# A fused decoder layer on one core: paired 64-row scores, a step projection run twice, and new engine orders

## What was changed

- Scores. Before, `q` is copied out as four masked 256-column parts for each half of a chunk, and each tile has eight matmuls of 128 rows by 64 weight columns, in pairs that fill the two halves of the output partitions. After, two masked copies of `q` are made for the whole chunk, side by side for each sequence, so that the weights are 64 rows by 128 columns; a tile has four matmuls, in pairs of the upper and the lower 64 rows, each of the pair into a bank of its own. The order of the rows in `probs` changes with it, and `values` picks them accordingly.
- The query projection is one matmul of 512 columns, not two of 256.
- The context is loaded twice into one doubled tile, and a value projection is one matmul with 128 weight columns, not two with 64.
- The step projection. Before: fp32, from a copy of the step rows. After: the step rows and their rounding rest lie with B in `bc`, the weights (with `b_dt` in rows of their own) are prepared once in a rounded form, and each half is one pass in the split format. It is run twice: ScalarE reads the first result for the absolute value alone, and VectorE reads the second for the maximum with 0 (the ReLU copy on ScalarE is gone).
- `make_du` is one instruction over both halves.
- `x_tok` is loaded straight into `x1`; several small tiles move into parameter columns that are free after the setup.
- The orders of all engines' steps in the steady iteration are new, iterations 0 and 1 have orders of their own, and the setup steps are reordered.

The core of the diff (the new orders left out):

```diff
-    for g in range(2):
-        for s in range(2):
-            q = qm[:, 2 * u + g, (t % 2) * P + s * SEQ:(t % 2) * P + (s + 1) * SEQ]
-            k = km[:, :, t * P + s * SEQ:t * P + (s + 1) * SEQ]
-            mm = pe.matmul(a_bank(name)[s * SEQ:(s + 1) * SEQ, g * 256:(g + 1) * 256],
-                           q, k, start=True, stop=True)
-    mm.then_inc(a_filled, 1)
+    for s in range(2):
+        b = 2 * t + s
+        for u in range(2):
+            rows = slice(64 * u, 64 * u + 64)
+            mm = pe.matmul(a_bank(f"sc{t}{u}")[:, s * 256:(s + 1) * 256], qm[rows, b * P:(b + 1) * P],
+                           km[rows, :, b * SEQ:(b + 1) * SEQ], start=True, stop=True)
+            if s == 1:
+                mm.then_inc(a_filled, 1)
...
-def q_part(A, half, g):
-    act.activation(qm[:, g, :], a_bank(f"q{half}")[:, 0:256], ACT.Identity,
-                   scale=qscale[:, 2 * g:2 * g + 1], bias=qscale[:, 2 * g + 1:2 * g + 2])\
+def q_part(A, g):
+    act.activation(qm[:].rearrange("p (b g t) -> p b g t", b=NB, g=2)[:, :, g, :],
+                   a_bank("q")[:].rearrange("p (b t) -> p b t", b=NB), ACT.Identity,
                    scale=qscale[:, 2 * g:2 * g + 1], bias=qscale[:, 2 * g + 1:2 * g + 2])\
...
-    for r in range(2):
-        mm = pe.matmul(a_bank(name)[r * SEQ:(r + 1) * SEQ, k * P:(k + 1) * P],
-                       ctxs[:, b * SEQ:(b + 1) * SEQ], pc("wv"), start=True, stop=True)
+    mm = pe.matmul(a_bank(name)[:, k * P:(k + 1) * P], ctxs[:, b].rearrange("p r t -> p (r t)"),
+                   pc("wv"), start=True, stop=True)
...
-def dt_proj(it, F, h):
-    pe.matmul(f_ps[:], pc("w_dt_rows", h * P, (h + 1) * P), att_cols, start=True, stop=True)
+def dt_proj(it, F, q, h, again):
+    pe.matmul(f_ps[:], w_dt_r[:, h * P:(h + 1) * P], bc[:, q, :], start=True, stop=True)
...
-    act.activation((du if k else dt)[:, p, h, :], f_ps[:], ACT.Abs if k else ACT.Relu,
-                   bias=pc("b_dt", h, h + 1)).then_inc(sp_parts, 1)
+    act.activation(du[:, p, h, :], f_ps[:], ACT.Abs).then_inc(sp_abs, 1)
...
-    dve.tensor_tensor(dt[:, p, h, :], dt[:, p, h, :], du[:, p, h, :], ALU.add).then_inc(dt_done, 1)
+    dve.wait_ge(f_filled, f_count(F, f"dr{h}"))
+    dve.scalar_tensor_tensor(dt[:, p, h, :], f_ps[:], 0.0, du[:, p, h, :], ALU.max, ALU.add)\
+        .then_inc(dt_done, 1)
-def make_du(F, p, h):
-    dve.tensor_tensor(du[:, p, h, :], dt[:, p, h, :], xc[:, p, h, :], ALU.mult).then_inc(du_done, 1)
+def make_du(F, p):
+    dve.tensor_tensor(du[:, p], dt[:, p], xc[:, p], ALU.mult).then_inc(du_done, 2)
...
-           "z0", "z1", "h17", "h19", "h21", "h23"]
-ODD_AFTER_OTHER = [1, 9, 17]
+           "z0", "z1", "h17", "h19", "dr0", "dr1", "h21", "h23"]
+ODD_AFTER_OTHER = [1, 9, 17, 21]
```

More of the change, by code:

```diff
@@ L363, in iteration @@
                     load_c(F, p, 3)
+                if A is not None:
+                    load_xtok(A)
             for it in range(min(START.values()), CHUNKS + max(START.values())):
@@ L377, in _ @@
             pe.wait_ge(par_in, 16)
-            pe.matmul(f_ps[:, 0:D], pc("bv").to_broadcast([P, P]), pc("wo"), start=True, stop=False)
-            pe.matmul(f_ps[:, 0:D], ones_row, pc("bo_row", rows=1), start=False, stop=True)\
+            pe.matmul(y_ps[:, 0:D], pc("bv").to_broadcast([P, P]), pc("wo"), start=True, stop=False)
+            pe.matmul(y_ps[:, 0:D], ones_row, pc("bo_row", rows=1), start=False, stop=True)\
                 .then_inc(setup["pe"], 1)
+            pe.wait_ge(spread_step, 8)
+            pe.matmul(f_ps[:, 0:E_IN], spread[:, 0], pc("w_dt_rows"), start=True, stop=False)
+            pe.matmul(f_ps[:, 0:P], spread[:, 1], ident, start=False, stop=False)
+            pe.matmul(f_ps[:, P:E_IN], spread[:, 2], ident, start=False, stop=True).then_inc(setup["pe"], 1)
             def hidden(it, c, u):
@@ L566, in x_proj @@
                     mm.then_inc(f_filled, 1)
-            def dt_proj(it, F, h):
[L569 to L573, removed]
+            def dt_proj(it, F, q, h, again):
+                wait_bank_read(pe, it, f"dr{h}" if again else f"dt{h}")
+                if not again and h == 0:
+                    pe.wait_ge(split_done, at(F, 2, 2))
+                pe.matmul(f_ps[:], w_dt_r[:, h * P:(h + 1) * P], bc[:, q, :], start=True, stop=True).then_inc(f_filled, 1)
             def broadcast_b(S, q, n):
@@ L722, in iteration @@
-                if A is not None:
-                    scores(it, A, 2, 1)
-                    scores(it, A, 3, 0)
-                if M is not None:
-                    hidden(it, M, 15)
-                if A is not None:
-                    scores(it, A, 3, 1)
-                if S is not None:
-                    broadcast_b(S, 1 - p, 11)
-                if M is not None:
-                    project(M, 2, 0)
-                if A is not None:
-                    probs_transposed(it, A, 2, 0)
@@ L991, in iteration @@
                     if X is not None:
+                        x_copy(X, 1 - p, 0)
+                        x_silu(X, 1 - p, 0)
                         x_copy(X, 1 - p, 1)
+                        x_silu(X, 1 - p, 1)
+                elif isinstance(it, int) and it == 1:
+                    if F is not None:
+                        c_copy(F)
+                    if S is not None:
+                        step_decay(S, 1 - p, 3, 0)
+                        step_decay(S, 1 - p, 3, 1)
+                    if F is not None:
+                        softplus_abs(F, p, 0)
+                        skip_term(F, A, p, 0)
+                    if S is not None:
+                        step_decay(S, 1 - p, 4, 0)
+                    if F is not None:
+                        skip_term(F, A, p, 1)
+                        softplus_abs(F, p, 1)
+                    if S is not None:
+                        step_decay(S, 1 - p, 4, 1)
+                        step_decay(S, 1 - p, 5, 0)
+                        step_decay(S, 1 - p, 5, 1)
+                        step_decay(S, 1 - p, 6, 0)
+                        step_decay(S, 1 - p, 6, 1)
+                        step_decay(S, 1 - p, 7, 0)
+                    if F is not None:
+                        softplus_exp(F, p, 0)
+                    if S is not None:
+                        step_decay(S, 1 - p, 7, 1)
+                    if F is not None:
+                        softplus_exp(F, p, 1)
+                    if S is not None:
+                        step_decay(S, 1 - p, 8, 0)
+                        step_decay(S, 1 - p, 8, 1)
+                        step_decay(S, 1 - p, 9, 0)
+                        step_decay(S, 1 - p, 9, 1)
+                        step_decay(S, 1 - p, 10, 0)
+                        step_decay(S, 1 - p, 10, 1)
+                        step_decay(S, 1 - p, 11, 0)
+                        step_decay(S, 1 - p, 11, 1)
+                        step_decay(S, 1 - p, 12, 0)
+                        step_decay(S, 1 - p, 12, 1)
+                        step_decay(S, 1 - p, 13, 0)
+                    if F is not None:
+                        softplus_ln(F, p, 0)
+                    if S is not None:
+                        z_copy(S, 0)
+                        step_decay(S, 1 - p, 13, 1)
+                        step_decay(S, 1 - p, 14, 0)
+                        step_decay(S, 1 - p, 14, 1)
+                        step_decay(S, 1 - p, 15, 0)
+                    if F is not None:
+                        softplus_ln(F, p, 1)
+                    if S is not None:
+                        z_copy(S, 1)
+                        z_silu(S, 0)
+                        step_decay(S, 1 - p, 15, 1)
+                    if F is not None:
+                        step_decay(F, p, 0, 0)
+                        step_decay(F, p, 0, 1)
+                        step_decay(F, p, 1, 0)
+                    if X is not None:
+                        x_copy(X, 1 - p, 0)
+                        x_copy(X, 1 - p, 1)
+                    if F is not None:
+                        step_decay(F, p, 1, 1)
+                        step_decay(F, p, 2, 0)
+                    if X is not None:
@@ L993, in iteration @@
                         x_silu(X, 1 - p, 0)
+                    if S is not None:
+                        z_silu(S, 1)
+                    if X is not None:
                         x_silu(X, 1 - p, 1)
+                    if F is not None:
+                        step_decay(F, p, 2, 1)
                 else:
@@ L1154, in iteration @@
                         softplus_ln(F, p, 0)
+                    if O is not None:
+                        ln_scale(O, 2, acc[:, p], 3)
+                    if F is not None:
                         softplus_ln(F, p, 1)
@@ L1500, in iteration @@
-                if S is not None:
-                    scan_input(S, 1 - p, 14)
-                if A is not None:
-                    normalise(A, 3, F)
-                if S is not None:
-                    scan(S, 14)
-                if M is not None:
```

(173 more changed lines are left out.)

945 lines of the change are left out of this document (482 added, 463 removed).

## The computation

```python
x = layernorm(x + mamba(x))          # selective scan, 256 channels, 16 states
x = layernorm(x + cross_attn(x, c))  # 16 heads of 8, keys and values from c
x = layernorm(x + moe(x))            # 8 experts, hidden 512, top 2

# mamba, the part that the change touches
x_dbl = x_conv @ W_xp.T              # 8 step rows, 16 rows of B, 16 of C
dt = softplus(dt_lo @ W_dt.T + b_dt)
h_t = exp(dt_t * A) * h_(t-1) + dt_t * B_t * x_conv_t
y_t = sum over n of h_t[n] * C_t[n]

# cross attention
scores = q @ k.T / sqrt(8); probs = softmax(scores); attn = probs @ v
```

## Baseline

| | before |
|---|---|
| median of 3 runs | 1758.2 us (1757.12 to 1758.22) |
| profiled execution, its own time | 1758.14 us |
| its span in the trace | 1756.4 us |
| busy over the span: PE (TensorE matmul) | 1600.7 us, 91% |
| PEld (weight load, overlaps PE) | 1206.0 us, 69% |
| DVE (VectorE) | 1504.0 us, 86% |
| ACT (ScalarE) | 1510.0 us, 86% |
| POOL (GpSimd) | 1346.4 us, 77% |
| mean granted clock of TensorE | 0.962 of full speed |

### Profiler output for the unedited kernel

One profiled execution on the slowest core, in us unless ns is written; L12 is line 12 of the kernel. 1 busy time (PEld: TensorE's weight loads), 2 busy tenths in 40 slices (PEclk: granted clock), 3 DMA queues, 4 the chain that ended last, 5 costly groups with the idle time before them and its releaser, 6 DMA issues.

```text
span 1756.4 us, 32093 instructions
## 1 busy us (share of the span) xinstructions
PE 1600.7 (91%) x11432; PEld 1206.0 (69%) x11432; DVE 1504.0 (86%) x2284; ACT 1510.0 (86%) x2313; POOL 1346.4 (77%) x743
## 2 busy tenths in 40 slices
PE   6467589999999999999999999999999998999997
PEld 2134367777777777777777777777777776777876
DVE  6899999999989898898989899898989999994321
ACT  5556589999999999999999999999999998987652
POOL 1999888797979789697978879796978978893000
PEclk9567899999999999999999999999999999999999
DMA  4212011121111111121211112111112111110000
GB/s 167 67 37 85 30 61 55 50 67 44 61 45 52 52 62 62 44 61 44 67 32 66 57 52 70 40 62 49 62 36 62 61 50 61 43 55 1 7 1 13
DMA packets 47194, 91.88 MB, mean 52 GB/s; under 512 B 5424, under 2 KB 5424, under 8 KB 46768
## 3 DMA queue, kind: packets, MB, share of 16 engines
q1 hardware_dynamic: 47024, 89.66, 15.6%
HBM read 84.92 MB, written 4.72 MB: 51 GB/s over the span
## 4 chain that ended last, share of the span: by engine, by line
ACT 33%; PE 31%; DVE 15%; issue 13%; POOL 7%; ACTq 0%; DVEq 0%; POOLq 0%
PE y_ps L400 10%; ACT hid L843 6%; ACT decay L834 5%; DVE state L1354 4%; ACT L834 4%; ACT L843 4%; DVE in_ps L1347 4%; POOL state L1544 4%; PE a_ps L425 3%; POOL ysum L1553 3%; DVE du L1397 3%; PE a_ps L549 3%; PE h_ps L390 3%; PE h_ps L392 2%; ACT x L849 2%
## 5 line engine op out<-in xcount | busy, mean ns | idle before, releaser
L1544 POOL TENSOR_TENSOR state<-state,c_all 128x1024 f32<-128x1024 f32 x256 | 629.4, 2464 | 172.1 <-DVE state L1354 170.0
L1553 POOL TENSOR_TENSOR ysum<-ysum,state 128x1024 f32<-128x1024 f32 x256 | 616.0, 2406 | 21.7 <-POOL state L1544 0.9
L1354 DVE TENSOR_TENSOR_SCAN state<-decay,in_ps 128x1024 f32<-128x1024 f32 x256 | 584.4, 2283 | 31.4 <-ACT decay L834 10.3
L400 PEld LDWEIGHTS y_ps<-w2s,hid 128*128 128x128 f32 x4096 | 492.1, 192 | 56.2 <-issue 33.2
L400 PE MATMUL y_ps<-w2s,hid 128*128 128x128 f32 x4096 | 514.4, 277 | 9.2 <-DVE acc L1338 8.1
L834 ACT ACTIVATE decay<-dt,par 128x504 f32<-128x504 f32 x512 | 336.3, 705 | 23.3 <-DVE state L1354 22.0
L1347 DVE TENSOR_TENSOR in_ps<-b_ps,du 128x1024 f32<-128x1024 f32 x256 | 313.4, 1224 | 33.4 <-PE b_ps L580 30.2
L843 ACT ACTIVATE hid<-h_ps,par 128x512 f32<-128x512 f32 x256 | 177.0, 691 | 80.0 <-PE h_ps L392 78.2
L580 PE MATMUL b_ps<-bc,select_r 128*128 128x512 f32 x256 | 145.2, 567 | 60.3 <-DVE in_ps L1347 53.2
L843 ACT ACTIVATE hid<-f_ps,par 128x512 f32<-128x512 f32 x256 | 177.2, 692 | 6.6 <-PE f_ps L392 5.8
L1338 DVE SCALAR_TENSOR_TENSOR acc<-y_ps,par,acc 128x128 f32<-128x128 f32 x448 | 124.6, 341 | 63.2 <-PE y_ps L400 63.2
(11 more groups left out here) (137 smaller groups left out, 2646.2 us busy)
## 6 DMA issues: line engine op xcount, KB each, us to landing
c_all<-c_rows SPq DMA_DIRECT2D x256, 256.0 KB, 3.2
xt<-x_t SPq DMA_DIRECT2D x16, 256.0 KB, 3.7
ctxs<-ctx_t SPq DMA_DIRECT2D x16, 256.0 KB, 4.2
xtok<-x_tok SPq DMA_DIRECT2D x16, 256.0 KB, 4.2
out<-acc SPq DMA_DIRECT2D x16, 256.0 KB, 3.4
hid<-w SPq DMA_DIRECT2D x1, 2048.0 KB, 9.7
w2s<-w SPq DMA_DIRECT2D x1, 2048.0 KB, 14.1
par<-params SPq DMA_DIRECT2D x1, 1005.5 KB, 4.8
```

The costliest lines, as they stand in the source:

```text
L400: mm = pe.matmul(y_ps[:, t * P:(t + 1) * P], hid[:, u % HID_RING, t * P:(t + 1) * P], w2s[:, u * D:(u + 1) * D], start=j == 0, stop=j == H ...
L1354: dve.tensor_tensor_scan(state_of(S, n).rearrange("p h t -> p (h t)"), decay[:, n % DECAY_RING].rearrange("p h t -> p (h t)"), in_ps[:].re ...
L1544: pool.tensor_tensor(h, h, c_all[:, n % C_RING, :].unsqueeze(1).to_broadcast([P, HALVES, TOK]), ALU.mult).then_inc(prod_done, 1)
L1553: pool.tensor_tensor(ysum[:, q], ysum[:, q], state_of(S, n), ALU.add).then_inc(add_done, 1)
```

## Forecast, written ahead of the run

The chain through TensorE, ScalarE and VectorE, no engine alone, sets the 98.2 us iteration; 3.1 us saved over 14 iterations (43 us) plus 4 at the start: 1758 - 47 = 1711 us, 1682 to 1742 in 8 of 10 cases.

## Measured

Run time went up by 1.4%.

| | before | after |
|---|---|---|
| median | 1757.66 us (1757.08 to 1758.22, 4 runs) | 1780.08 us (1779.17 to 1784.55, 4 runs) |
| profiled execution, its own time | 1758.14 us | 1779.17 us |
| its span | 1756.4 us | 1777.4 us |
| mean granted clock of TensorE | 0.962 | 0.950 |

The ratio is 1.0138, with a 95% interval of 1.0123 to 1.0152: the kernel is 22 us slower.

What follows compares the result with a forecast made beforehand.

Steps and rivals of the forecast that it cites:

- That ScalarE and VectorE would lose 4.4 and 2.5 us of work per iteration: Steady iteration: fewer query and ReLU copies save ScalarE 4.4 us; one `du` multiply and PSUM-reading `dt` adds save VectorE 2.5.
- two multiplies of 1.755 us each: VectorE's `du`: two multiplies at 1.755 us become one of 1024 columns, 1.2 us or up to 2.3 with waiting.
- That TensorE would lose 5 us: TensorE per iteration: 4.0 us from scores if paired rows overlap, about 1 from value and step projections.
- the 4.0: TensorE's scores: 32 instructions instead of 64 save 4.0 us of 8.0 a chunk if upper and lower rows overlap.
- The value projection: TensorE: the value and step projections together may give about 1 us more per iteration.
- That a saving counts because all three engines shrink, 3.1 us per iteration: Steady part: savings count fully only where all three engines shrink, as here; taken as 3.1 us per iteration.
- That new orders bring a little, and that waits open and close: Steady iteration: VectorE's 2.5 us is the shortest relief; some waits close, others open; 3.1 us taken.
- That the leaner orders of the start give 4 us: Start of the kernel: leaner orders may give 4 us beyond the 43 us of the full iterations.
- The rival of the prediction: Strongest opposite case, 1774 us: no pair overlap, blocking second step projection, new waits; slower was given 0.07.
- Its first part: Rival's scores on TensorE: the paired upper and lower rows do not overlap, so nearly nothing is saved there.
- Its second: Rival's step part: the second step projection blocks the hidden units behind `f_ps`.
- Its third: Rival's orders: the new orders open waits of 1 us per iteration beyond the relief.

## Afterwards

### Why the prediction was wrong

It said 1711 us (1682 to 1742) and a faster kernel with a chance of 0.90; it was 1780 us. The main cause of the measured outcome is that new waits took more time than the removed work gave back. Put into the old orders, the paired scores cost 41 us and the rest of the change 7, and the new orders gave 25 back. In those new orders one wait, ScalarE's for hidden unit 31 of the experts, is worth 15 us.

**That ScalarE and VectorE would lose 4.4 and 2.5 us of work per iteration: right in size.** Ten iterations of the trace after have 26.1 us less for query copies, 13.3 less for the ReLU copies and 1.9 less for the absolute values, together 4.1 us per iteration. VectorE has about 2.2 us less for `du` and 0.9 less for `dt`. Small instructions of the experts' choice took 0.9 more (20.1 us and not 11.5 for the 60 of one form), which leaves 2.2. The prediction read `du` as two multiplies of 1.755 us each; they were one of 0.66 and one of 2.85 us, and the long one was waiting beside a GpSimd instruction. The saving on `du` is above all that wait.

**That TensorE would lose 5 us: too much, it was 3.3.** The scores gave 3.5 of the 4.0. The value projection gave nothing: 21.9 us in ten iterations before, 24.2 after, for the same columns in full width. The old pairs of 64 weight columns had overlapped already. The step projection stood at 20.5 and 19.8 us.

**That a saving counts because all three engines shrink, 3.1 us per iteration: this step failed.** An iteration became 1.3 us longer. The prediction asked of the paired scores only whether they overlap. It did not ask what a pair holds while it does: both PSUM banks. With the new scores alone put on the kernel before, the time rose from 1759 to 1800 us, though work went away. VectorE reads the two banks one after the other, TensorE may start the next tile only behind the second read, and VectorE may go on only when both are full. In the trace of that run TensorE waited 2.55 us between tiles 2 and 3, and VectorE 1.99 us. The same scores without pairs, bank by bank, took 1783 us with more TensorE work. The paired ones with a scan and two projections put between the tiles took 1769 us. So the tie of the two banks is shown to cost time; how much of the 41 us is the tie, and how much comes from issuing a tile's scores together, is not.

The Trainium skill, page "TensorEngine Tiling (Array Packing)", section "Gotcha 1: PSUM Pressure", says that different row tiles write to different PSUM banks and that software has to see to the synchronization. The kernel is written so, and the 2.55 and 1.99 us are what the synchronization of a pair cost in this trace.

**That new orders bring a little, and that waits open and close: the balance was wrong.** The new orders are worth 25 us to the changed kernel (1805 us with the old ones). They put work between the tiles: in ten iterations TensorE's wait at the scores is 10.1 us with them and 39.1 without, VectorE's 3.7 and 33.9. But they open waits elsewhere. TensorE computed hidden unit 31 behind the output projection and the last part of the value projection, while ScalarE's order had nothing to do ahead of its activation: 3.6 us idle in an iteration. With this unit computed earlier the kernel took 1764.7 us, 15 us less. So the 22 us are, to within 1 us, 41 for the scores and 7 for the rest, both in the old orders, less 25 by the new orders; without this one wait the new orders would have brought 40. The split holds for the old orders only: with the old scores put into the new orders the kernel took 1814 us, 34 more than with the paired ones.

**That the leaner orders of the start give 4 us: they gave nothing.** The add that closes the first chunk's attention starts at 195.8 us, 1.0 later than before.

**The rival of the prediction** (pairs that do not overlap, a second step projection that blocks its bank, and new orders whose waits exceed the relief by 1 us per iteration; 1774 us) had the sign right. Its first part did not hold: pairs overlap. Its second was not the cost: with a single projection the kernel took 1809 us, 29 more, as VectorE's two adds behind it then took 4.9 us and not 1.4. Its third came close: 1.3 us per iteration.

**What stays open.** With hidden unit 31 moved, three engines still have 2 to 4 us less work per iteration than before, and the kernel is still 0.3% slower. The trace shows many waits of 0.6 to 2.7 us in place of it, such as 25.0 us in ten iterations in which VectorE waits for the attention values. Which of them close the circle was not tried, so most of the 69 us between forecast and time is not divided among them. The turn of the loop grew as well (13.0 us in four waits of TensorE in the changed kernel, 7.0 before); its cause was not tried either. Nor was the kernel before tried with its own steps moved in the way that brought the paired scores from 1800 to 1769 us.

### What to carry to other kernels

Before packing matmuls into row halves, list what a pair must own: if it takes both buffers through which two engines alternate, the alternation is gone, and the overlap inside the pair must be worth more than the two waits. Where such a pair pays, put other work of both engines between one pair's last read and the next pair. When several engines are each busy 92 to 96% in one circle of waits, as here, a saving of work on all of them is not yet a saving of time: look for the wait that will take its place, and read idle time ahead of each changed step first. A mean of few instructions can hide two very different ones: ask for the shortest and the longest before pricing a change by it.

### What the runs showed of the hardware

A wait of TensorE has a tail. With the paired scores put on the kernel before, its granted clock stood at 0.53 and 0.62 for the next two stretches of 2 us after 2.55 idle us, near the 1.2 GHz level, and eight score instructions took 1.87 us and not 1.14. The same is seen at the turn of the loop in the changed kernel. Here TensorE stood idle 3.18 us, the granted clock of the two stretches from 705 to 709 us was 0.58 and 0.56, and the three passes of a hidden unit took 0.79, 0.63 and 0.63 us, where they took 0.50, 0.40 and 0.39 elsewhere:

```profile
705.77 0.79 PE L404 MATMUL h_ps<-x2t_hi,w_hi 128*128 128x512 f32 x1 [3.18 <-issue]
706.36 0.63 PE L405 MATMUL h_ps<-x2t_hi,w_lo 128*128 128x512 f32 x1
706.79 0.63 PE L406 MATMUL h_ps<-x2t_lo,w_hi 128*128 128x512 f32 x1
```

In the kernel before, at one turn of the loop, 1.91 idle us were followed by 0.92 and then 0.50 in stretches of 2 us.

The Trainium skill, page "TensorE: Matmul & The Clock Gate", section "Part 1: The HAM clock gate", describes the low level as the default that activity releases. The rows agree: it returns after an idle time and leaves again once matmuls run.

The second surprise is `du` and `dt` on VectorE. In the kernel before, the two multiplies of 512 columns from SBUF have a mean of 1.755 us, but one of the pair took 0.66 us and the other 2.85:

```profile
782.00 3.43 DVE L1397 TENSOR_TENSOR du<-dt,xc 128x512 f32<-128x512 f32 x2
```

```profile
782.22 2.66 POOL L1544 TENSOR_TENSOR state<-state,c_all 128x1024 f32<-128x1024 f32 x1
```

The second multiply starts at 782.59 us, while GpSimd is at work, and ends at 785.44, 0.55 us behind GpSimd's end. Between 500 and 1500 us all 20 multiplies and all 20 `dt` adds (1.16 us on average, both inputs in SBUF) end 0.55 to 0.56 us behind the end of the GpSimd instruction in which they started. After the change the adds have one input in PSUM and take 0.68 to 0.69 us, also where GpSimd works throughout. The one multiply of 1024 columns, 1.20 us, starts 0.23 us ahead of GpSimd's next, and it is now that one which takes longer: 3.19 us, with a median of 2.38 for its kind. The price can also move to a small instruction. This one took 0.19 us before, and ends 0.05 us behind a GpSimd instruction:

```profile
716.80 1.88 DVE L1480 TENSOR_TENSOR probs_t<-probs_t 128x32 f32<-128x32 f32 x1
```

So in this kernel a VectorE instruction with both inputs in SBUF, started while GpSimd works on SBUF, waited for it to end. No run varied this alone. The nearest is the changed kernel with a single step projection, whose adds again read both inputs from SBUF: they took 2.45 us on average and ended 0.55 us behind GpSimd's instruction, all 18 of them.
